# Folding the attention output: identity matmuls replaced by an aligned add and transposes

### Which function is being tuned?

```python
xn = _layernorm(xp, gamma1, beta1)
qkv = xn @ w_qkv + b_qkv
q, k, v = (to_heads(u) for u in jnp.split(qkv, 3, axis=-1))
scores = jnp.einsum('bhqd,bhkd->bhqk', q, k) * scale
attn = jax.nn.softmax(scores, axis=-1)
o = jnp.einsum('bhqk,bhkd->bhqd', attn, v)
o = _layernorm(o_as_tokens, gamma2, beta2)
o = o @ w_out + b_out + xn
return x + transpose_back(o)
```

### Which lines change?

The halves are brought together before TensorE sees them. ScalarE copies the bank to `ot` in unit 2 as before (TAKE). SyncE then starts a DMA that copies the lower half, partitions 64 to 127, to a tile `ot_low` on partitions 0 to 63, and GpSimd adds it to `ot[0:64]` in place, ahead of its work of unit 3. TensorE folds in unit 4 (FOLD). It transposes all 128 partitions of `ot` into 128 columns, and four such results are written 64 columns apart in one bank, so that each overwrites the unused half of the one before. The denominators are placed behind them. In the last step of a batch the fold comes one output tile later. The loads of the Q/K and V weights move from unit 16 to unit 20.

```diff
-LOAD_QK, LOAD_V = 16, 16
+LOAD_QK, LOAD_V = 20, 20
-FOLD = {UPB * n + LAG: n - 1 for n in range(NT)}
+TAKE = {UPB * n + LAG: n - 1 for n in range(NT)}
+FOLD = {UPB * n + LAG + 2: n - 1 for n in range(NT)}
-OPEN = 4
+OPEN = 5
...
+        ot_low = sb("ot_low", [DH, W])
...
+            def bring_low(slot, q):
+                sp.wait_ge(ot_ready, slot.h * NT + (q + 1))
+                sp.dma_start(ot_low[:, :], ot[DH:P, :]).then_inc(low_in, 16)
...
+            def add_halves(slot, q):
+                pool.wait_ge(low_in, slot.h * (16 * NT) + 16 * (q + 1))
+                nc.gpsimd.tensor_tensor(ot[0:DH, :], ot[0:DH, :], ot_low[:, :], ALU.add).then_inc(both_ready, 1)
...
             def unit(slot, u):
+                if u - 1 in TAKE and not (slot.first and TAKE[u - 1] < 0):
+                    add_halves(slot, TAKE[u - 1])
                 pool.wait_ge(ph_ready, slot.units + (u + 1))
...
-                if u in FOLD and not (slot.first and u == LAG):
-                    take_output(slot, FOLD[u])
+                if u in TAKE and not (slot.first and TAKE[u] < 0):
+                    take_output(slot, TAKE[u])
...
-                src = ps[:, bank, 0:4 * (DH + 1)].rearrange("p (t c) -> p t c", c=DH + 1)
-                nc.vector.reciprocal(rden[:, :], src[:, :, DH]).then_inc(rden_ready, 1)
+                src = ps[:, bank, 0:4 * DH].rearrange("p (t c) -> p t c", c=DH)
+                nc.vector.reciprocal(rden[:, :], ps[:, bank, 5 * DH:5 * DH + 4]).then_inc(rden_ready, 1)
...
-                pe.wait_ge(ot_ready, slot.h * NT + (q + 1))
+                pe.wait_ge(both_ready, slot.h * NT + (q + 1))
                 pe.wait_ge(acc_ready, slot.units + (q + 1) * UPB)
                 for i in range(4):
-                    o, w = i * (DH + 1), slice(i * P, (i + 1) * P)
-                    nc.tensor.matmul(ps[:, bank, o:o + DH], ot[:, w], fold[:, :], start=True, stop=True)
-                    last = nc.tensor.matmul(ps[:, bank, o + DH:o + DH + 1], acc[:, q % 2, w], ones[:, :],
+                    w = slice(i * P, (i + 1) * P)
+                    nc.tensor.transpose(ps[:, bank, i * DH:i * DH + P], ot[:, w], ident[:, :])
+                    last = nc.tensor.matmul(ps[:, bank, 5 * DH + i:5 * DH + i + 1], acc[:, q % 2, w], ones[:, :],
                                             start=True, stop=True)
...
-                        if (t, c) == (0, 0):
+                        if (t, c) == (0, 1):
                             fold_output(after, -1, bank=BANK_ACC)
```

More of the change, by code:

```diff
@@ L187, in program @@
         ident = sb("ident", [P, P])
-        fold = sb("fold", [P, DH])
         ones = sb("ones", [P, 1])
@@ L214, in program @@
         ps = ctx.enter_context(nc.psum_tensor("ps", [P, 8, W], F32))
-        const_set, const_ready, fold_ready, par_in = sem("const_set"), sem("const_ready"), sem("fold_ready"), sem("par_in")
+        const_set, const_ready, par_in = sem("const_set"), sem("const_ready"), sem("par_in")
         bias_ready = sem("bias_ready")
@@ L241, in program @@
         acc_step, acc_ready, pv_done = sem("acc_step"), sem("acc_ready"), sem("pv_done")
-        fold_full = sem("fold_full")
+        fold_full, low_in, both_ready = sem("fold_full"), sem("low_in"), sem("both_ready")
         ot_ready, rden_ready, o_ready, o_out = sem("ot_ready"), sem("rden_ready"), sem("o_ready"), [sem("o_out0"), sem("o_out1")]
@@ L350, in _ @@
             sp.wait_ge(w_out, 64 * NK)
+            def bring_low(slot, q):
+                sp.wait_ge(ot_ready, slot.h * NT + (q + 1))
+                sp.dma_start(ot_low[:, :], ot[DH:P, :]).then_inc(low_in, 16)
             def beside(b, p, slot, u):
                 s, b_h = slot.odd, p * 2 + slot.odd
+                if u in TAKE and not (slot.first and TAKE[u] < 0):
+                    bring_low(slot, TAKE[u])
                 if not slot.has_next:
                     beside_last(b, slot, u)
-                if u in FOLD and not (slot.first and u == LAG) and (slot.has_next or FOLD[u] < 0):
+                if u in FOLD and not (slot.first and FOLD[u] < 0) and (slot.has_next or FOLD[u] < 0):
                     q = FOLD[u]
@@ L392, in batch @@
                     beside(b, HEADS // 2 - 1, slot, u)
+                bring_low(Slot(b + 1, 0, 0), -1)
                 if not final:
@@ L479, in batch @@
                     unit(slot, u)
+                add_halves(Slot(b + 1, 0, 0), -1)
                 if not final:
@@ L722, in take_fold @@
                 dest = ob[:, q * 4:(q + 1) * 4, C - DH:C] if direct else o_st[:, q % 2, :, :]
-                nc.vector.tensor_tensor(dest, src[:, :, 0:DH],
+                nc.vector.tensor_tensor(dest, src,
                                         rden[:, :].rearrange("p (t o) -> p t o", o=1).to_broadcast([P, 4, DH]),
@@ L823, in unit @@
                 steps = max_steps(slot, u)
-                folds = u in FOLD and not (slot.first and u == LAG)
+                folds = u in FOLD and not (slot.first and FOLD[u] < 0)
                 for i in range(2):
@@ L840, in _ @@
             dve.wait_ge(const_ready, 1)
-            nc.vector.tensor_tensor(fold[:, :], ident[:, 0:DH], ident[:, DH:P], ALU.add).then_inc(fold_ready, 1)
             nc.vector.tensor_tensor(bias_y[:, :], par[:, 1, :], par[:, 4, :], ALU.add).then_inc(bias_ready, 1)
@@ L1098, in folds @@
             def folds(slot, u):
-                return u in FOLD and not (slot.first and u == LAG)
+                return u in FOLD and not (slot.first and FOLD[u] < 0)
             def steps_before(slot, u):
@@ L1173, in _ @@
             pe.wait_ge(const_ready, 2)
-            pe.wait_ge(fold_ready, 1)
             for i in range(2):
```

### Where does the old version spend its time?

The page is one execution under the profiler, slowest core; times in us unless marked ns, Lnnn a source line. Parts: engine busy times, 40 slices in busy tenths (PEclk is TensorE's granted clock), DMA queues, the critical chain, the costliest instruction groups (busy, mean ns, idle before and its releaser), DMA issues. The chain is left out here.

```text
span 3843.3 us, 62339 instructions
## 1 busy us (share of the span) xinstructions
PE 3613.7 (94%) x16432; PEld 2862.2 (74%) x16432; DVE 3241.8 (84%) x5438; ACT 2595.0 (68%) x3802; POOL 2663.9 (69%) x1104
## 2 busy tenths in 40 slices
PE   3999999998899999999889999999988999999988
PEld 1788888876578888887657888787765888888866
DVE  6888888888888888888978888888887888888885
ACT  2577777777367777777636777777753777777774
POOL 5577777776367777777556777777835777777772
PEclk8999999999899999999989999999998999999999
DMA  5222212212422221222242222221223222222122
GB/s 217 61 45 45 47 39 50 42 43 100 134 61 45 48 42 37 48 45 74 79 126 48 45 50 45 50 44 40 76 89 103 49 45 50 45 49 45 39 75 77
DMA packets 326332, 239.48 MB, mean 62 GB/s; under 512 B 225616, under 2 KB 250192, under 8 KB 322896
## 3 DMA queue, kind: packets, MB, share of 16 engines
q1 hardware_dynamic: 325968, 235.29, 24.0%
HBM read 86.02 MB, written 56.62 MB: 37 GB/s over the span
## 5 line engine op out<-in xcount | busy, mean ns | idle before, releaser
L437 POOL TENSOR_TENSOR pl<-probs,ph 128x1024 fp32r<-128x1024 f32 x1024 | 2448.2, 2402 | 837.7 <-ACT ph L550 829.5
L687 DVE TENSOR_REDUCE nm<-ps 128x1 f32<-128x512 f32 x2048 | 1386.5, 683 | 330.4 <-PE ps L1003 326.5
L546 ACT ACTIVATE probs<-ps 128x512 f32<-128x512 f32 x2048 | 1110.3, 594 | 399.3 <-PE ps L1052 375.7
L550 ACT ACTIVATE ph<-probs 128x1024 fp32r<-128x1024 f32 x1024 | 1086.0, 1061 | 298.5 <-PE ps L1033 290.5
L1032 PE MATMUL ps<-ph,v_hl 128*128 128x512 f32 x2048 | 821.7, 401 | 32.6 <-POOL pl L437 17.2
L1051 PE MATMUL ps<-q_hh,k_hl 128*128 128x512 f32 x2048 | 814.8, 398 | 19.7 <-ACT probs L546 19.4
L1052 PE MATMUL ps<-q_lm,k_h 128*128 128x512 f32 x2048 | 810.2, 396 | 0.0
L1033 PE MATMUL ps<-pl,v_hl 128*128 128x512 f32 x2048 | 805.9, 394 | 0.0
L1003 PE MATMUL ps<-k_hl,q_hh 128*128 128x512 f32 x2048 | 697.8, 415 | 39.4 <-DVE nm L687 14.9
L709 DVE TENSOR_TENSOR ps<-ps,probs 128x512 f32<-128x512 f32 x896 | 619.2, 691 | 8.3
L705 DVE TENSOR_TENSOR ps<-ps,probs 128x512 f32<-128x512 f32 x896 | 619.4, 691 | 7.3 <-ACT probs L546 5.1
(11 more groups left out here) (102 smaller groups left out, 2736.4 us busy)
## 6 DMA issues: line engine op xcount, KB each, us to landing
q_hh<-rs SPq DMA_DIRECT2D x224, 128.0 KB, 2.3
k_hl<-rs SPq DMA_DIRECT2D x224, 128.0 KB, 2.4
xb<-in_x_dram SPq DMA_DIRECT2D x16, 1024.0 KB, 8.0
w_halves<-w_scratch SPq DMA_DIRECT2D x128, 128.0 KB, 2.7
z_scratch<-xb SPq DMA_DIRECT2D x16, 1024.0 KB, 4.5
vt<-z_scratch SPq DMA_DIRECT2D x64, 256.0 KB, 3.0
out_dram<-vt SPq DMA_DIRECT2D x64, 256.0 KB, 3.2
k_h<-rs SPq DMA_DIRECT2D x112, 128.0 KB, 2.4
```

What stands on the lines that cost most here:

```text
L437: nc.gpsimd.tensor_tensor(pl[:, u % 2, :], probs[:, u % 2, :], ph[:, u % 2, :], ALU.subtract).then_inc(pl_ready, 1)
L546: e = nc.scalar.activation(probs[:, u % 2, i * W:(i + 1) * W], ps[:, BANK_S[(2 * u + i + 64 * s) % 3], :], ACT.Exp, scale=SCALE).then_inc( ...
L550: nc.scalar.activation(ph[:, u % 2, :], probs[:, u % 2, :], ACT.Copy).then_inc(ph_ready, 1)
L687: nc.vector.tensor_reduce(nm4[:, q % 2, i, kc:kc + 1], ps[:, BANK_MX[n % 2], :], op=ALU.max, axis=AX.X, negate=True).then_inc(mx_free[n % ...
```

### What were the times without the change?

| | before |
|---|---|
| time, median of 3 (lowest to highest) | 3842.64 us (3842.5 to 3846.62) |
| profiled execution, its own time | 3845.16 us |
| its span | 3843.3 us |
| TensorE busy, matmul | 3613.7 us (94%) |
| VectorE busy | 3241.8 us (84%) |
| GpSimd busy | 2663.9 us (69%) |
| ScalarE busy | 2595.0 us (68%) |
| mean granted TensorE clock | 0.973 of full |

### Faster or slower?

Run time went up by 3.8%.

| | before | after |
|---|---|---|
| time, median | 3843.0 us (4 runs) | 3990.3 us (4 runs, 3987.1 to 3996.4) |
| ratio | 1 | 1.038 (95% interval 1.037 to 1.040) |
| span of the profiled execution | 3843.3 us | 3985.4 us |
| mean granted TensorE clock | 0.973 | 0.962 |
| TensorE busy, matmul | 3613.7 us | 3588.6 us |

A forecast was written before the change was run, and what follows sets the result against it. TensorE was taken to set the pace in most units, GpSimd and ScalarE in the four last slots. Terms of -42 (folds), +8 (add) and +10 us (batch ends) summed to -24 us, giving 3819 us, range 3790 to 3848.

The forecast's parts named there:

- The fold gets 0.5 us cheaper on TensorE: TensorE's fold: four transposes replace the first eight of 16 instructions, about 1.2 us expected against 1.71 us.
- The saving is worth 0.5 us at 84 of 128 folds, and only where no work of TensorE follows does the emptying of the bank cost; 42 us: TensorE's folds: some 84 gain 42 us; those moved beside no projection wait about 1 us for VectorE, counted as no gain.
- The weight loads have units to spare: Weight loads: expected to have units to spare, with no cost entered in the sum.
- GpSimd's add of 1.2 us is free in most heads and costs up to 19 us in the last ones, with 8 us counted, and its DMA has units to spare: GpSimd's 64 x 512 add: idle time or the later fold covers it except in last slots; DMA adds no cost.
- The end of each image slips by 2.5 us: Batch end: fold one tile of 12 matmuls later, VectorE's reciprocal slips about 2.5 us, four times, 10 us lost.
- GpSimd passes its add on to TensorE at every second fold: Rival, GpSimd only 0.29 us idle per plain unit: 77 us lost against 64 won, 3865 us; slower by over 0.2%: 0.15.

### Why was the prediction wrong?

The main cause of the measured outcome is not one thing but the placing of the new work in two in-order queues, SyncE's and VectorE's. With the weight loads alone put back from unit 20 to unit 16 the kernel took 3918.1 us instead of 3990.3, so their place cost 72 us. With the old fold merely moved from unit 2 to unit 4, and nothing else of the change, it took 3890.1 us beside 3848.4 us for the kernel before, so the place of the fold cost 42 us. All else in the change, the DMA, the add, the transposes and the fold one output tile later at the end of an image, adds the remaining 3918.1 - 3890.1 = 28 us, and not in the middle heads of an image, which last 102.2 us against 102.5 us: of the 23 us between the two profiled executions the last heads of the four images add 11 us, what comes behind their last units 20 us, and the other heads give 9 us back. The three make 142 us of the 147 us; the kernel before was 5 us slower in that group of runs than beside the changed kernel.

Point by point:

- **The fold gets 0.5 us cheaper on TensorE.** Right, and a little more: 1.10 us against 1.71 us in the timelines.
- **The saving is worth 0.5 us at 84 of 128 folds, and only where no work of TensorE follows does the emptying of the bank cost; 42 us.** This step failed. The prediction took TensorE's work behind the fold as the cover for the move, and did not look at where VectorE stands in unit 4. Unit 3 has no projection, and the sixteenth reduction of a block and the reduction of the row come due; in a unit 4 that was looked at VectorE began the reciprocal 2.41 us after the start of the new fold, and 2.39 us after the start of the old fold moved there. So even with four projection matmuls as cover TensorE waited, at 112 folds 112.2 us in all, against 13.9 us before. Unit 4 lasted 5.59 us with the new fold, with the old one, and with the add and its DMA left out. With VectorE emptying the bank before its second sum, and the loads at unit 16, the kernel took 3850.4 us, 68 us less than with the loads alone put back, so VectorE's lateness was the price. The heads before the last then took 26 us less than in the kernel before, where 42 us had been forecast; no run shows how much of that the cheaper fold gave.
- **The weight loads have units to spare.** This step failed, and it was the dearest. The loads were counted against their own use, four or more units on, and the use was right for Q and K. But in SyncE's queue they stand ahead of the four DMAs of the row of maxima, which unit 24 needs, and they take 6.8 us to issue. TensorE stood still for 3.2 us in the place looked at, and then ran the matmuls of unit 24 at half clock, as in 7 of the 12 heads with such a stop. With the row issued ahead of the loads 42 of the 72 us came back (3947.9 us), and then the V weights, used in unit 24 as well, came 2.0 us late.
- **GpSimd's add of 1.2 us is free in most heads and costs up to 19 us in the last ones, with 8 us counted, and its DMA has units to spare.** The place was right and the size was not: the add took 1.31 us, and with the add and its DMA left out the kernel took 3952.4 us. That is 38 us less than the changed kernel, 24 us of it in the four last heads. Some 15 of those 24 us lie in one unit (8.56 against 4.91 us, four times), where GpSimd waited for the DMA of the halves. It landed after 2.2 us in the median and after 7.5 to 8.5 us in the four places where 3.6 MB of loads for the output stage stood before it, so there it had no room.
- **The end of each image slips by 2.5 us.** The right sign, and more than twice the size: from the last unit of an image to the first of the next it took 153.5, 153.7 and 152.6 us against 146.9, 147.1 and 144.0 us before, and the end of the last image 3 us more, so 25 us in all, where 10 us were counted. It was still 152 to 153 us with the add and its DMA left out, and 147 to 148 us with only the fold in the units moved, which leaves the fold one output tile later, or its new form there, as what the slower runs have in common. The tile was not moved back alone, so this is argued. The clock was low for longer there too (137 us against 89 us between the images), and how much of the slip that explains is open.
- **The rival was that GpSimd passes its add on to TensorE at every second fold, 3865 us.** It was the wrong rival: with the add and its DMA left out the heads before the last took some 7 us less in all, so the add stayed covered there.
- **The clock was not in the sum.** It was at the lower level for some 303 us against 207 us, an estimate from the mean granted clock. In a stretch bound by TensorE each us of it costs half a us, as matmuls then start 0.43 us apart and not 0.23. In the first six heads of each image it was low for 65 us in all in the changed kernel, in units 24 and 29 above all, and for none in the kernel before or with the loads put back to unit 16. So up to about 32 us of the 72 us, an estimate, went by the clock after the stops, and it is a part of that loss and not another cause. Not every loss has it: with only the old fold moved the kernel was 42 us slower at a granted clock of 0.972 to 0.974, as high as before.

The range had been set from the sizes of the terms that were seen. None of its width stood for the order of queues, and both missed terms lie there.

### What carries over to other kernels?

When work is moved to another place, follow every engine that has to act on it there, not only the one that runs it: whoever empties the buffer sets the price, and may be behind just at that place. Compare when it is free with when it is asked, as one compares the end of the fold with the start of the reciprocal. And a DMA queue that one engine issues in program order has to be read as a queue: nine loads that looked to be in no hurry cost 72 us. Of these, 42 us came back when the four small DMAs with the earlier deadline were put ahead of them, and then the loads themselves came late.

### What was not expected of the hardware?

- Issuing adds up where small transfers stand in line: in units 20 to 24 nine loads and four row DMAs took 6.8 and 2.45 us of SyncE's time, about 0.6 to 0.8 us each, while a row DMA landed in 2.0 us (median from issue).
- A stop of TensorE of 3.2 us was followed by a granted clock near the lower level (0.55 in the stretch behind it), in which matmuls began 0.43 us apart and not 0.23 us. So the loss was the stop and about half as much again: units 23 and 24 grew by 2.75 and 1.51 us. But in 5 of 12 heads a stop in the same unit left the full clock, and unit 24 took 3.76 us there and not 5.35 us. The trace does not say what parts the two.
- Four 128-row transposes that overlap in one bank, with eight ones matmuls between, took 1.10 us, 12 instructions at 0.09 us, against 16 at 0.107 us for the identity matmuls. Four transposes of V in a row, which do not overlap, took 0.35 us in the kernel before, also 0.09 us each. What the overlapping writes cost was not isolated: with the ones matmuls between them a transpose started about 0.14 us before the instruction behind it.
